# Expert layers and gate logits in plain fp32 matmuls, in place of three products of split parts

## The chip, the cores and the metric

The kernel runs on one core of a Trainium2 chip, in one launch. The metric is the device time of an execution in microseconds (us); lower is better. Three runs of the kernel before took 1864.84, 1866.02 and 1855.45 us.

## The reference

One pre-norm transformer block in fp32 over 8 sequences of 1024 tokens, width 256. The attention has 16 heads of 16 and a small gate on the attention rows; the second half is a mixture of experts. Cut to what matters here:

```python
x = L0_attn_x                                    # (8, 1024, 256)
x = x + attention(layernorm(x))                  # causal, 16 heads, rows scaled by a small gate
h = layernorm(x).reshape(-1, 256)
logits = h @ gate_w.T                            # 8 experts
scores = sigmoid(logits)                         # 2 of 4 groups, then 2 of 8 experts per token
ew = chosen weights, normalised, times 2.5       # (tokens, 8)
u = silu(einsum('td,efd->tef', h, w1)) * einsum('td,efd->tef', h, w3)   # 8 experts, 128 wide
y = einsum('tef,edf,te->td', u, w2, ew)
shared = (silu(h @ shared_gate_w.T) * (h @ shared_up_w.T)) @ shared_down_w.T   # 256 wide
x = x + y + shared
```

## The kernel before

**Order of the work.** The host side of the kernel contains a planner, `plan_work` (class `Plan`), that lists every piece of work as an item with an engine, an assumed cost in ns, a due time, the items it needs, and the PSUM banks it takes and frees. `Plan.run` is a list scheduler: engine by engine it takes the ready item with the earliest due time (a change of TensorE's tiling costs extra), and what it writes down is the order of instructions on each of the five engines. Inside `build`, every engine then walks its own list (`all_work`), with semaphores for the waits. So assumed costs and dependences decide the order everywhere, and no engine looks ahead at run time. Where the planner sees TensorE idle for 500 ns or more while a PV sum is open, `keep_busy` (L802) adds bf16 matmuls of zeros.

**Items.** For each batch of 1024 tokens: layer norm and projections (AT, AQ, AV), row maxima of the logits (M on TensorE, MR on VectorE, L1473 and L1476), scores (QK, L1864), exponentials (EX on ScalarE, L1294), the causal mask (MK on GpSimd, L1118), sums with the values (PV, L1884), then the second half in four quarters of 256 tokens: output projection (CW, L1893), residual and layer norm, transposes (CT), gate logits (CG), routing. All batches run software-pipelined: the second half of one batch lies beside the attention of the next.

**The expert layers.** They come in units. A dense unit (EU, HT, ED) of a quarter runs two of the 128-wide blocks over 128 tokens, as 512 columns: the two shared blocks of each quarter of batches 0 to 6 take two units each (56 units), and in the last batch all ten blocks run densely, ten units a quarter (40 units): 96 dense units. In batches 0 to 6 the experts' tokens are scattered to DRAM into rows by expert and run as 72 pair units: two tiles of 128 tokens, each with the weights of its own expert, whose column is read from a register (256 columns each). One unit is a chain over three engines:

- EU on PE (`expert_up`, L1994): x2 transposed (stationary) times the gate and up weights (moving), summed over two halves of 128 rows;
- ET on ACT (tanh, L1357), EP and EM on DVE (silu and product, L1728, L1740, L1744);
- HT on PE (`turn_h`, L2004): two 128x128 transposes;
- HH on ACT (`expert_high`, L1372): the transposed h from PSUM, rounded to fp32r, into `h_hi`;
- HL on DVE (`expert_low`, L1755): h minus `h_hi`, into `h_lo`;
- ED on PE (`expert_down`, L2025): h times the down weights, 256 columns, two products a unit.

**Split precision.** A product of these layers is three fp32r matmuls: high by high, low weight by high x, high weight by low x. A gate logit (CG, `logits`, L1916) is built the same way from `x2h`, `x2l`, `gw_hi`, `gw_lo`. The parts of x come from ACT (CH, XH: L1315, L1324) and DVE (CU, XO: L1518, L1525); those of the weights are made once, between 112 and 219 us, by ACT (WH, L1393) and GpSimd (WP, L1180) from six chunks of 640 KB that are loaded one after the other into the later `xnb` buffer (WF). The other fp32 products (CW, AQ, AV, PV) are plain fp32 matmuls; each of those shows in the trace as two MATMUL records, each with a weight load of its own.

```python
for t, cs, to in work:                       # expert_up
    for k in range(KE):
        for j, (x, w) in enumerate(((x2h, w13_hi), (x2h, w13_lo), (x2l, w13_hi))):
            last = mm(bank(item)[:, to], x[:, buf, k, t * P:(t + 1) * P], w[:, k, cs],
                      start=(k == 0 and j == 0), stop=(k == KE - 1 and j == 2))
```

Of the kernel before, what the change touches and what calls it, by code (L numbers as in the profile page):

```python
# [147 lines left out]
UPRIGHT = [False for _ in UNITS]  # L148
# [128 lines left out]
def plan_work():  # L277
# [134 lines left out]
    def expert(n, q, u, due, ready, last_of_bank=True):  # L412
        z = UNIT_NO[n, q, u]
        two = UNITS[z - 2] if z > 1 else ()
        free = [("ED",) + two] if z > 1 else []
        add("PE", ("EU", n, q, u), 1490 if q == QS or UPRIGHT[z] else 1350, due, ready + [("ET",) + two], 1, FULL)
        add("ACT", ("ET", n, q, u), 390, due + 700, [("EU", n, q, u)] + ([("HL" if UPRIGHT[z - 2] else "HT",) + two] if z > 1 else []))
# [4 lines left out]
        if UPRIGHT[z]:  # L422
            add("ACT", ("HH", n, q, u), 390, due + 1500, [("EM", n, q, u)] + free)
            add("DVE", ("HL", n, q, u), 420, due + 1500, [("HH", n, q, u)])
        else:
            add("PE", ("HT", n, q, u), 280, due + 1500, [("EM", n, q, u)] + free, 1, FULL)
            add("ACT", ("HH", n, q, u), 390, due + 2000, [("HT", n, q, u)] + free)
            add("DVE", ("HL", n, q, u), 420, due + 2000, [("HH", n, q, u)], frees=(("HT", n, q, u), None))
        add("PE", ("ED", n, q, u), 700, due + 2500, [("HL", n, q, u)], int(q == QS or u == 0), FULL)

    def quarter(n, q):
# [22 lines left out]
        for i in range(QT):  # L454
            add("ACT", ("CN", n, q, i), 390, pre + 11000, [("CK", n, q), ("SX", n - 1, 2 * TILES - 1)] + (
                [("WP", FFN_CHUNKS - 1)] if n == 0 else []))
# [11 lines left out]
        for i in range(quarter_units(n)):  # L468
            expert(n, q, i, begin + i * 3000, low + [("WP", FFN_CHUNKS - 1)])
# [17 lines left out]
    def pair(n, u):  # L487
# [6 lines left out]
        add("ACT", ("XH", n, u), 600, due - 2000, [("XT", n, u)])  # L494
        add("DVE", ("XO", n, u), 690, due - 2000, [("XH", n, u)], frees=(("XT", n, u), None))
        expert(n, QS, u, due, [("XO", n, u), ("RO", n, ROUTE[n].index("columns"))])
# [77 lines left out]
def build(nc, ins, out):  # L574
# [3 lines left out]
    with ExitStack() as ctx:  # L578
# [6 lines left out]
        def dram(name, shape, dt=F32):  # L585
# [12 lines left out]
        w13_hi = sb("w13_hi", [P, KE, BLOCKS * 2 * F], F32R)  # L598
        w13_lo = sb("w13_lo", [P, KE, BLOCKS * 2 * F], F32R)
        w2_hi = sb("w2_hi", [P, BLOCKS * E], F32R)  # L600
        w2_lo = sb("w2_lo", [P, BLOCKS * E], F32R)
        logits_t = sb("logits_t", [P, Q])
        gw = logits_t[:, 0:KE * EXPERTS].rearrange("p (k e) -> p k e", e=EXPERTS)
        gw_hi = sb("gw_hi", [P, KE, EXPERTS], F32R)
        gw_lo = sb("gw_lo", [P, KE, EXPERTS], F32R)
# [55 lines left out]
        x2h = sb("x2h", [P, 2, KE, Q], F32R)  # L661
        x2l = sb("x2l", [P, 2, KE, Q], F32R)
# [28 lines left out]
        h_hi = sb("h_hi", [P, 2, Q], F32R)  # L691
        h_lo = sb("h_lo", [P, 2, Q], F32R)
# [9 lines left out]
        wf_in, wf_hi, wf_lo = sem("wf_in"), sem("wf_hi"), sem("wf_lo")  # L702
        gw_split, const_set, ones_set = sem("gw_split"), sem("const_set"), sem("ones_set")
# [18 lines left out]
        ct_full, c_hi, cg_full, cg_tanh, cj_full, route, px_full = (sem(n) for n in ("ct_full", "c_hi", "cg_full", "cg_tanh", "cj_full", "route", "px_full"))  # L722
        eu_full, e_tanh, e_gate, ht_full, h_high, h_split, ed_full = (
            sem(n) for n in ("eu_full", "e_tanh", "e_gate", "ht_full", "h_high", "h_split", "ed_full"))
        r_st, xs_ld, y_ld, r_ld, out_st = ([sem(f"{n}{i}") for i in range(2)] for n in ("r_st", "xs_ld", "y_ld", "r_ld", "out_st"))
        xs_clear = [sem(f"xs_clear{i}") for i in range(2)]
        xs_st, xt_full, xs_hi, ys_st, y_scaled, y_one, y_mix = (
            sem(n) for n in ("xs_st", "xt_full", "xs_hi", "ys_st", "y_scaled", "y_one", "y_mix"))
# [24 lines left out]
        def turned(z):  # L753

            return z + 1 - sum(UPRIGHT[:z + 1])

        def upright(z):

            return sum(UPRIGHT[:z + 1])

        def gates_ups(n, q, u):

            both = bank(("EU", n, q, u))
            if UPRIGHT[UNIT_NO[n, q, u]]:
                return both[:, 0:Q].rearrange("p (t f) -> p t f", t=QT), both[:, Q:].rearrange("p (t f) -> p t f", t=QT)
            both = both.rearrange("p (t c) -> p t c", t=QT)
            return both[:, :, 0:F], both[:, :, F:]

        def high_of(n, c, v):
# [3 lines left out]
            place = xs[:, v % 2, :, :] if c == 0 else (x1[:, v % 2, :, :], x2h[:, v % 2, :, :].bitcast(F32))[v // 2]  # L773
            return place.rearrange("p t e -> p (t e)").bitcast(F32R)

        def low_of(n, c, v):
            if n or c == 0 and v == 0:
                return ql[:]
            place = (None, yab[:, 0, :, :], yab[:, 1, :, :], rr[:])[v] if c == 0 else (
                x2l[:, 0, :, :].bitcast(F32), x2l[:, 1, :, :].bitcast(F32), oc[:], lb[:])[v]  # L780
# [31 lines left out]
        wf_raw = xnb[:].rearrange("p t e -> p (t e)")[:, 0:BLOCKS * F]  # L812

        def ffn_halves(i):
            if i < 4:
                w, k = divmod(i, KE)
                return tuple(x[:, k, :].rearrange("p (b w f) -> p b w f", w=2, f=F)[:, :, w, :] for x in (w13_hi, w13_lo)) + (
                    wf_raw.rearrange("p (b f) -> p b f", f=F),)
            cs = slice((i - 4) * BLOCKS // 2 * E, ((i - 4) * BLOCKS // 2 + BLOCKS // 2) * E)
            return w2_hi[:, cs], w2_lo[:, cs], wf_raw  # L820

        @block.sync
        def _(sp):
# [36 lines left out]
            def load_constants(item):  # L860
# [5 lines left out]
                sp.dma_start(gw, ins["gate_w"].rearrange("(k p) n -> p k n", p=P)).then_inc(wc_in, 16)  # L866
# [134 lines left out]
            def load_ffn(item, i):  # L1001
                if i:
                    sp.wait_ge(wf_lo, i)
                    fence(sp)
                sp.dma_start(wf_raw, ins["wf"][i]).then_inc(wf_in, 16)
# [9 lines left out]
        def _(pool):  # L1015
# [158 lines left out]
            def split_ffn(item, i):  # L1174
                if i == 0:
                    pool.wait_ge(gw_split, 1)
                    nc.gpsimd.tensor_tensor(gw_lo[:], gw, gw_hi[:], ALU.subtract).then_inc(gw_split, 1)
                pool.wait_ge(wf_hi, i + 1)
                hi, lo, raw = ffn_halves(i)
                nc.gpsimd.tensor_tensor(lo, raw, hi, ALU.subtract).then_inc(wf_lo, 1)  # L1180

# [3 lines left out]
                                    "CB": mix_one, "CC": mix_two,  # L1185
# [882 lines left out]
```

## Time and profile before

| | us |
|---|---|
| median of three runs | 1864.84 |
| the three runs | 1864.84, 1866.02, 1855.45 |
| the profiled execution's own time | 1859.44 |
| span of the profiled execution | 1857.7 |

The mean granted clock of TensorE in the profiled execution is 0.96 of full speed. In the rows below, times are us unless marked ns. PE is TensorE's matmuls, PEld its weight loads, DVE VectorE, ACT ScalarE, POOL GpSimd; L1994 is line 1994 of the kernel. Records of neighbouring matmuls overlap, since a matmul is fed while the one before it drains, so a record's length is not the time between two of them; in the chain of waits the pieces don't overlap.

### The profile page before, as it was taken

The page shows a single profiled execution, that of the slowest core. Times are in us where ns is not written, and L with a number is a line of the kernel's source. Part 1 is how long each engine was busy: PE and PEld are TensorE (multiplying, and loading weights), DVE is VectorE, ACT ScalarE, POOL GpSimd, SP SyncE. Part 2 cuts the span into 40 slices and gives each one's busy share as a digit, 9 for nine tenths or more (in the row PEclk, how much of TensorE's full clock was granted, in tenths as well). Part 3 has the DMA queues.
Part 4 walks back from the last instruction along what each step waited for, and adds up shares of the span by engine and source line. Part 5 has one row for each costly group of instructions (what it writes and reads, how often), then busy time and mean ns, then how long its engine had stood idle before and what let it go on. Part 6 is the DMA issues. An engine that isn't in the chain of part 4 may idle for free.

```text
span 1857.7 us, 36373 instructions
## 1 busy us (share of the span) xinstructions
PE 1685.1 (91%) x12802; PEld 996.9 (54%) x12802; DVE 1294.3 (70%) x2528; ACT 1081.8 (58%) x1808; POOL 771.5 (42%) x1126
## 2 busy tenths in 40 slices
PE   6898889888998999999998889999998889998899
PEld 3444345434643565555554456555664556665677
DVE  4777667866686677777687657867687557863566
ACT  3567646655556555675547655476556665667432
POOL 4424512542236221632228752352207772166740
PEclk9699999989999899999999889999999999999899
DMA  5565644643345343644546654544524763346430
GB/s 158 154 198 184 183 142 140 190 119 104 104 129 155 107 106 113 180 106 126 150 115 178 195 169 125 152 129 122 152 82 146 224 180 112 106 150 195 132 102 12
DMA packets 192722, 261.36 MB, mean 141 GB/s; under 512 B 19617, under 2 KB 127265, under 8 KB 192545
## 3 DMA queue, kind: packets, MB, share of 16 engines
q1 hardware_dynamic: 181792, 229.67, 42.6%
q0 software_dynamic: 10752, 29.37, 5.4%
q8 instruction: 105, 1.72, 0.4%
q14 instruction: 73, 0.59, 0.1%
HBM read 130.98 MB, written 127.40 MB: 139 GB/s over the span
## 4 chain that ended last, share of the span: by engine, by line
PE 48%; DVE 12%; DMA 11%; ACT 9%; POOL 8%; issue 8%; SPq 4%; POOLq 0%; DVEq 0%; ACTq 0%
PE ps_all L1994 11%; PE ps_all L1884 8%; DVE mx L1476 7%; PE ps_all L2025 5%; ACT probs L1294 5%; PE ps_all L1832 4%; PE ps_all L1864 4%; DMA qk_s<-ql 4%; PE ps_all L1816 3%; PE ps_all L1802 3%; PE ps_all L1893 3%; POOL yab L1159 2%; POOL xs_s L1148 2%; PE ps_all L2004 2%; PE ps_all L1916 1%
## 5 line engine op out<-in xcount | busy, mean ns | idle before, releaser
L1476 DVE TENSOR_REDUCE mx<-ps_all 128x2 f32<-128x1024 f32 (+2 forms) x640 | 618.0, 1005 | 127.8 <-PE ps_all L1832 75.5
L1294 ACT ACTIVATE probs<-ps_all 128x1024 f32<-128x1024 f32 x576 | 569.8, 1026 | 216.2 <-PE ps_all L1864 214.2
L1884 PE MATMUL ps_all<-probs,vaug 128*32 128x512 f32 (+3 forms) x3072 | 321.6, 517 | 32.4 <-POOL probs L1118 29.3
L1832 PE MATMUL ps_all<-k_st,q_st 63*128 63x512 f32 (+3 forms) x1536 | 300.5, 422 | 55.4 <-ACT probs L1294 28.1
L1118 POOL TENSOR_SCALAR_AFFINE_SELECT probs<-probs 128x512 f32<-128x512 f32 x256 | 161.5, 646 | 420.1 <-ACT probs L1294 419.3
L1864 PE MATMUL ps_all<-q_st,k_st 64*128 64x512 f32 (+3 forms) x1536 | 261.9, 400 | 25.4 <-ACT probs L1294 12.9
L1832 PEld LDWEIGHTS ps_all<-k_st,q_st 63*128 63x128 f32 x1536 | 151.1, 194 | 172.5 <-ACT probs L1294 60.9
L1864 PEld LDWEIGHTS ps_all<-q_st,k_st 64*128 64x128 f32 x1536 | 129.8, 191 | 158.8 <-issue 83.2
L1728 DVE SCALAR_TENSOR_TENSOR act_t<-act_t,ps_all 128x256 f32<-128x256 f32 x168 | 70.1, 419 | 159.6 <-ACT act_t L1357 159.2
L1994 PE MATMUL ps_all<-w_hi,x2h 128*128 128x512 f32 (+1 forms) x480 | 169.7, 354 | 9.4 <-issue 4.9
L1994 PE MATMUL ps_all<-w_lo,x2h 128*128 128x512 f32 (+1 forms) x480 | 158.8, 331 | 0.0
L1994 PE MATMUL ps_all<-w_hi,x2l 128*128 128x512 f32 (+1 forms) x480 | 158.5, 330 | 0.0
L1357 ACT ACTIVATE act_t<-ps_all 128x256 f32<-128x256 f32 x168 | 64.5, 386 | 154.2 <-PE ps_all L1994 140.5
L1884 PEld LDWEIGHTS ps_all<-probs,vaug 128*32 128x32 f32 x3072 | 72.0, 111 | 144.8 <-issue 80.6
L1148 POOL DMA_INDIRECT xs_s<-xnb,slot_u x112 | 111.3, 994 | 64.9 <-issue 35.8
L1159 POOL DMA_INDIRECT yab<-ys_s,slot_u x112 | 108.1, 966 | 52.4 <-issue 26.5
L1839 PE MATMUL ps_all<-bars 64*128 64x64 bf16 x2048 | 121.9, 200 | 0.0
L2025 PE MATMUL ps_all<-w_hi,h_hi 128*128 128x256 f32 (+1 forms) x336 | 110.5, 329 | 4.2 <-DVE h_lo L1755 3.6
L1994 PEld LDWEIGHTS ps_all<-w_hi,x2h 128*128 128x128 f32 x480 | 92.7, 193 | 30.5 <-issue 21.5
L1372 ACT CAST h_hi<-ps_all 128x256 fp32r<-128x256 f32 x168 | 60.7, 375 | 76.4 <-PE ps_all L2004 76.2
L1755 DVE TENSOR_TENSOR h_lo<-ps_all,h_hi 128x256 fp32r<-128x256 f32 x168 | 69.5, 419 | 43.9 <-ACT h_hi L1372 43.7
L1127 POOL TENSOR_TENSOR oc<-oc,lb 128x512 f32<-128x512 f32 x32 | 41.0, 1281 | 138.3 <-DMA x<-in_x 138.3
(195 smaller groups left out, 2942.3 us busy)
## 6 DMA issues: line engine op xcount, KB each, us to landing
qk_s<-qh SPq DMA_DIRECT2D x116, 256.0 KB
q_st<-qk_s SPq DMA_DIRECT2D x128, 192.0 KB, 3.6
k_st<-qk_s SPq DMA_DIRECT2D x128, 192.0 KB, 4.6
xs<-xs_s SPq DMA_DIRECT2D x72, 256.0 KB
ys_s<-ysb SPq DMA_DIRECT2D x72, 256.0 KB
o_s<-o_sb SPq DMA_DIRECT2D x64, 256.0 KB
qk_s<-ql SPq DMA_DIRECT2D x57, 256.0 KB
xs_s<-ysb SPq DMA_DIRECT2D x20, 512.0 KB, 6.0
```

What stands on the lines that cost most here:

```text
L1118: last = nc.gpsimd.affine_select(out=block, in_=block, compare_op=ALU.is_ge, fill=0.0, base=0, pattern=[[0, GROUP], [1, P]], channel_multi ...
L1148: nc.gpsimd.indirect_dma_start(xs_s[i % 2], bass.IndirectOffsetOnAxis(ap=slot_u[:, n % 4, a, t:t + 1], axis=0), xnb[:, t, :], None).then_i ...
L1159: nc.gpsimd.indirect_dma_start(yab[:, t % 2, a, :], None, ys_s[SET_OF[n] % 2], bass.IndirectOffsetOnAxis(ap=slot_u[:, n % 4, a, t:t + 1], ...
L1294: nc.scalar.activation(to, of, ACT.Exp, scale=DH ** -0.5).then_inc(freed[release[item][0]], 1)
L1476: last = nc.vector.tensor_reduce(to[:, :, p, qt % QPC], both[:, :, at:at + keys], X_AXIS, ALU.max)
L1728: nc.vector.scalar_tensor_tensor(out=a, in0=a, scalar=1.0, in1=gates, op0=ALU.add, op1=ALU.mult).then_inc(e_gate, 1)
L1832: last = mm(bank(item, j)[:, to:to + keys], q_st[r, q_half(n, g, c), p, qt % QPC * P:(qt % QPC + 1) * P], k_st[r, k_half(n, g, kc), p, 0:k ...
L1839: last = mm(bank(item, j)[:, end:end + P // 2], bars[r, h, 1, :], bars[r, h, 0, lo:lo + P // 2], start=False, stop=(h == 1))
L1864: last = mm(bank(item, j)[:, to:to + cols], k_st[r, k_half(n, g, kt // QPC), a, kt % QPC * P:(kt % QPC + 1) * P], q_st[r, q_half(n, g, c), ...
L1884: last = mm(bank(first)[32 * h:32 * h + 32, q0 - c * CHUNK:], vaug[:, kt, g, h * VW:h * VW + 32], probs[:, s % 2, h, at:at + cols], start= ...
L1994: last = mm(bank(item)[:, to], x[:, buf, k, t * P:(t + 1) * P], w[:, k, cs], start=(k == 0 and j == 0), stop=(k == KE - 1 and j == 2))
L2025: last = mm(bank(first)[:, t * E:(t + 1) * E], h[:, z % 2, i * P:(i + 1) * P], w[:, cs], start=(item == first and i == 0 and j == 0), stop ...
```

## The change

Each product becomes one fp32 matmul: `w13`, `w2`, `gw`, `x2t` and `h_t` are fp32 tiles in place of high and low ones. HL, CU and XO on DVE and WH and WP are gone; HH, CH and XH stay as plain copies on ACT and free the PSUM bank themselves. The six weight chunks are loaded straight into place, with no wait between them. The planner's costs of EU, ED and CG are new, and so the order on every engine is worked out anew. The unused variant `UPRIGHT` goes; the first batch's low query and key parts, which lay in `x2l`, get a buffer of their own. The core of the diff:

```diff
-        add("PE", ("EU", n, q, u), 1490 if q == QS or UPRIGHT[z] else 1350, due, ready + [("ET",) + two], 1, FULL)
+        add("PE", ("EU", n, q, u), 1760, due, ready + [("ET",) + two], 1, FULL)
...
-            add("ACT", ("HH", n, q, u), 390, due + 2000, [("HT", n, q, u)] + free)
-            add("DVE", ("HL", n, q, u), 420, due + 2000, [("HH", n, q, u)], frees=(("HT", n, q, u), None))
-        add("PE", ("ED", n, q, u), 700, due + 2500, [("HL", n, q, u)], int(q == QS or u == 0), FULL)
+        add("ACT", ("HH", n, q, u), 390, due + 2000, [("HT", n, q, u)] + free, frees=(("HT", n, q, u), None))
+        add("PE", ("ED", n, q, u), 900, due + 2500, [("HH", n, q, u)], int(q == QS or u == 0), FULL)
...
-            add("ACT", ("CH", n, q, i), 380, pre + 11000, [("CT", n, q, i)])
-            add("DVE", ("CU", n, q, i), 430, pre + 11000, [("CH", n, q, i)], frees=(("CT", n, q, i), None))
-        low = [("CU", n, q, i) for i in range(QT)]
-        add("PE", ("CG", n, q), 750, pre + 14000, low, 1, FULL)
+            add("ACT", ("CH", n, q, i), 380, pre + 11000, [("CT", n, q, i)], frees=(("CT", n, q, i), None))
+        turned = [("CH", n, q, i) for i in range(QT)]
+        add("PE", ("CG", n, q), 880, pre + 14000, turned, 1, FULL)
...
-        add("ACT", ("XH", n, u), 600, due - 2000, [("XT", n, u)])
-        add("DVE", ("XO", n, u), 690, due - 2000, [("XH", n, u)], frees=(("XT", n, u), None))
+        add("ACT", ("XH", n, u), 600, due - 2000, [("XT", n, u)], frees=(("XT", n, u), None))
...
-        add("SP", ("WF", i), ISSUE, begin, [("WP", i - 1)], lands=5500, early=begin)
-        add("ACT", ("WH", i), 1300, begin + 6000, [("WF", i), ("WC",)])
-        add("POOL", ("WP", i), 2900, begin + 8000, [("WH", i)])
+        add("SP", ("WF", i), ISSUE, begin, [("WC",)], lands=5500, early=begin)
...
-                    for t, (xx, w) in enumerate(((x2h, gw_hi), (x2h, gw_lo), (x2l, gw_hi))):
-                        last = mm(bank(item)[0:EXPERTS, 0:Q], w[:, k, :], xx[:, buf, k, :],
-                                  start=(k == 0 and t == 0), stop=(k == KE - 1 and t == 2))
+                    last = mm(bank(item)[0:EXPERTS, 0:Q], gw[:, k, :], x2t[:, buf, k, :], start=(k == 0), stop=(k == KE - 1))
...
-                        for j, (x, w) in enumerate(((x2h, w13_hi), (x2h, w13_lo), (x2l, w13_hi))):
-                            last = mm(bank(item)[:, to], x[:, buf, k, t * P:(t + 1) * P], w[:, k, cs],
-                                      start=(k == 0 and j == 0), stop=(k == KE - 1 and j == 2))
+                        last = mm(bank(item)[:, to], x2t[:, buf, k, t * P:(t + 1) * P], w13[:, k, cs], start=(k == 0), stop=(k == KE - 1))
...
-                    for j, (h, w) in enumerate(((h_hi, w2_hi), (h_hi, w2_lo), (h_lo, w2_hi))):
-                        last = mm(bank(first)[:, t * E:(t + 1) * E], h[:, z % 2, i * P:(i + 1) * P], w[:, cs],
...
+                    last = mm(bank(first)[:, t * E:(t + 1) * E], h_t[:, z % 2, i * P:(i + 1) * P], w2[:, cs],
+                              start=(item == first and i == 0), stop=(q == QS or u >= quarter_units(n) - QT and i == 1), skip_group_check=True)
```

On PE, at the end of the program before (last units of batch 7; 512 columns are EU, 256 columns ED, `act_t` the transpose HT):

```order
L2004 MATMUL ps_all<-ident,act_t 128x128 x2
L1994 MATMUL ps_all<-w_hi,x2h 128x512
L1994 MATMUL ps_all<-w_lo,x2h 128x512
L1994 MATMUL ps_all<-w_hi,x2l 128x512
L1994 MATMUL ps_all<-w_hi,x2h 128x512
L1994 MATMUL ps_all<-w_lo,x2h 128x512
L1994 MATMUL ps_all<-w_hi,x2l 128x512
L2025 MATMUL ps_all<-w_hi,h_hi 128x256
L2025 MATMUL ps_all<-w_lo,h_hi 128x256
L2025 MATMUL ps_all<-w_hi,h_lo 128x256
L2025 MATMUL ps_all<-w_hi,h_hi 128x256
L2025 MATMUL ps_all<-w_lo,h_hi 128x256
```

Now, on PE at the same place (L1895 is EU, L1919 ED, L1904 HT; a row's x2 are two products):

```order
L1904 MATMUL ps_all<-ident,act_t 128x128 x2
L1895 MATMUL ps_all<-w,x2t 128x512 x2
L1919 MATMUL ps_all<-w,h_t 128x256 x2
L1895 MATMUL ps_all<-w,x2t 128x512 x2
L1904 MATMUL ps_all<-ident,act_t 128x128 x2
L1895 MATMUL ps_all<-w,x2t 128x512 x2
L1919 MATMUL ps_all<-w,h_t 128x256 x2
L1904 MATMUL ps_all<-ident,act_t 128x128 x2
L1919 MATMUL ps_all<-w,h_t 128x256 x2
```

Six matmuls of EU became two products and six of ED two; units still follow one another with nothing else between them, and the last ones are interleaved a little differently.

On DVE at the end of the program before (L1728 is EP, L1740 EM, L1755 HL, L1761 the last addition to x):

```order
L1755 TENSOR_TENSOR h_lo<-ps_all,h_hi 128x256
L1728 SCALAR_TENSOR_TENSOR act_t<-act_t,ps_all 128x256
L1740 SCALAR_TENSOR_TENSOR act_t<-act_t,rank,ps_all 128x128 x2
L1755 TENSOR_TENSOR h_lo<-ps_all,h_hi 128x256
L1728 SCALAR_TENSOR_TENSOR act_t<-act_t,ps_all 128x256
L1740 SCALAR_TENSOR_TENSOR act_t<-act_t,rank,ps_all 128x128 x2
L1755 TENSOR_TENSOR h_lo<-ps_all,h_hi 128x256 x2
L1761 TENSOR_TENSOR x<-ps_all,x 128x512
```

Now, on DVE at the same place (L1654 is EP, L1666 EM, L1677 the last addition):

```order
L1654 SCALAR_TENSOR_TENSOR act_t<-act_t,ps_all 128x256
L1666 SCALAR_TENSOR_TENSOR act_t<-act_t,rank,ps_all 128x128 x2
L1654 SCALAR_TENSOR_TENSOR act_t<-act_t,ps_all 128x256
L1666 SCALAR_TENSOR_TENSOR act_t<-act_t,rank,ps_all 128x128 x2
L1677 TENSOR_TENSOR x<-ps_all,x 128x512
```

The subtraction between HH and ED is gone, and DVE keeps EP and EM of each unit.

On PE, a pair unit in the middle of the program before (ISA and REGISTER_ALU work out the column of the expert's weights):

```order
L1994 ISA
L1994 MATMUL ps_all<-w_hi,x2h 128x256
L1994 REGISTER_ALU
L1994 MATMUL ps_all<-w_lo,x2h 128x256
L1994 MATMUL ps_all<-w_hi,x2l 128x256
L1994 ISA
L1994 MATMUL ps_all<-w_hi,x2h 128x256
```

Now, on PE, a pair unit's four products:

```order
L1895 MATMUL ps_all<-w,x2t 128x256
L1895 ISA
L1895 MATMUL ps_all<-w,x2t 128x256
L1895 ISA
L1895 MATMUL ps_all<-w,x2t 128x256
L1895 ISA
L1895 MATMUL ps_all<-w,x2t 128x256
```

Of twelve matmuls four products are left, with one register instruction each.

## Rows read from the trace of the kernel before

**Rows 1.** Page: the span, each engine's busy time, and shares of the chain.

```profile
span 1857.7 us, 36373 instructions
...
PE 1685.1 (91%) x12802; PEld 996.9 (54%) x12802; DVE 1294.3 (70%) x2528; ACT 1081.8 (58%) x1808; POOL 771.5 (42%) x1126
...
PE 48%; DVE 12%; DMA 11%; ACT 9%; POOL 8%; issue 8%; SPq 4%; POOLq 0%; DVEq 0%; ACTq 0%
PE ps_all L1994 11%; PE ps_all L1884 8%; DVE mx L1476 7%; PE ps_all L2025 5%; ACT probs L1294 5%; PE ps_all L1832 4%; PE ps_all L1864 4%; DMA qk_s<-ql 4%; PE ps_all L1816 3%; PE ps_all L1802 3%; PE ps_all L1893 3%; POOL yab L1159 2%; POOL xs_s L1148 2%; PE ps_all L2004 2%; PE ps_all L1916 1%
```

**Rows 2.** Chain of waits, 1800 to 1858 us: start, length, piece.

```profile
by line: PE ps_all L1994 49.6%; PE ps_all L2025 23.4%; PE ps_all L2004 7.6%; PE ps_all L1916 3.8%; PE ps_all L1893 3.0%; DVE x L1761 1.2%; DVE act_t L1740 1.1%; PE ps_all L1901 0.8%; DVE x2l L1518 0.8%; DVE h_lo L1755 0.8%; PE ps_all L1923 
...
1813.42 0.86 PE ps_all L1893 x4
...
1836.56 1.38 PE ps_all L1994 x6
...
1840.25 0.69 PE ps_all L2025 x6
...
1852.79 0.43 DVE h_lo L1755
```

**Rows 3.** Chain of waits, 1556 to 1600 us.

```profile
1580.01 1.73 PE ps_all L1893 x8
1581.74 0.72 PE ps_all L2025 x6
...
1597.50 1.41 PE ps_all L1994 x12
1598.91 0.70 PE ps_all L2025 x6
```

**Rows 4.** Chain of waits, 1316 to 1340 us.

```profile
1316.61 1.72 PE ps_all L1816 x4
```

**Rows 5.** Chain of waits, 110 to 225 us.

```profile
175.36 0.86 ACT w_hi L1393
```

**Rows 6.** Groups of DVE by form: operands, count, busy us, mean ns, idle before.

```profile
L1476 DVE TENSOR_REDUCE mx<-ps_all 128x2 f32<-128x1024 f32 x384 | 460.6, 1220 | 109.4 <-PE ps_all L1832 75.5 <-PE ps_all L1839 32.2 <-issue 0.5
...
L1755 DVE TENSOR_TENSOR h_lo<-ps_all,h_hi 128x256 fp32r<-128x256 f32 x168 | 69.5, 419 | 43.9 <-ACT h_hi L1372 43.7
...
L1525 DVE TENSOR_TENSOR x2l<-ps_all,x2h 128x512 fp32r<-128x512 f32 x72 | 48.8, 684 | 25.4 <-ACT x2h L1324 25.0
...
L1518 DVE TENSOR_TENSOR x2l<-ps_all,x2h 128x256 fp32r<-128x256 f32 x64 | 24.9, 418 | 14.3 <-ACT x2h L1315 14.0
```

**Rows 7.** Waits: who waited for whom, us in total, times, longest.

```profile
PEld ps_all L1832 <- DVE mx L1476: 39.5, 72, 2.1
...
PEld ps_all L1864 <- DVE mx L1476: 32.0, 53, 1.2
...
PE ps_all L1832 <- DVE mx L1476: 13.5, 37, 1.1
```

**Rows 8.** Source view of L1180, the weights' low parts on POOL.

```profile
L1180 POOL TENSOR_TENSOR w_lo<-xnb,w_hi x6: 2904/2912/2932, 115.2 to 215.8; 128x1280 fp32r<-128x1280 f32 x6
```

**Rows 9.** Windows: stretch, us, PE, PEld, DVE, ACT, POOL busy, granted clock, DMA, GB/s.

```profile
800.00:1000.00 200.00, 190.42 (x1529) 110.21 (x1525) 154.54 (x297) 120.63 (x196) 65.77 (x95) 1.00 0.45 130
1000.00:1200.00 200.00, 183.34 (x1389) 108.43 (x1388) 136.79 (x261) 119.34 (x213) 101.36 (x147) 0.95 0.57 164
```

**Rows 10.** Groups of PE weight loads, by form.

```profile
L1994 PEld LDWEIGHTS ps_all<-w_lo,x2h 128*128 128x128 f32 x480 | 93.0, 194 | 5.6
...
L1893 PEld LDWEIGHTS ps_all<-wo,oc 128*128 128x128 f32 x256 | 45.1, 190 | 10.2 <-issue 5.0
```

**Rows 11.** Windows, whole span, weight loads and matmuls of L1994, then L2025, then L1916.

```profile
0.00:1858.00 1858.00, 274.44 (x1440) 214.90 (x1440) 0.96 0.48 141
...
0.00:1858.00 1858.00, 159.71 (x1008) 134.46 (x1008) 0.96 0.48 141
...
0.00:1858.00 1858.00, 31.87 (x192) 15.95 (x192) 0.96 0.48 141
```

More of the change, by code:

```diff
@@ L147 @@
 UNIT_NO = {unit: z for z, unit in enumerate(UNITS)}
-UPRIGHT = [False for _ in UNITS]
 def look_of(n, q, u=0):
@@ L415, in expert @@
         free = [("ED",) + two] if z > 1 else []
-        add("PE", ("EU", n, q, u), 1490 if q == QS or UPRIGHT[z] else 1350, due, ready + [("ET",) + two], 1, FULL)
-        add("ACT", ("ET", n, q, u), 390, due + 700, [("EU", n, q, u)] + ([("HL" if UPRIGHT[z - 2] else "HT",) + two] if z > 1 else []))
+        add("PE", ("EU", n, q, u), 1760, due, ready + [("ET",) + two], 1, FULL)
+        add("ACT", ("ET", n, q, u), 390, due + 700, [("EU", n, q, u)] + ([("HT",) + two] if z > 1 else []))
         add("DVE", ("EP", n, q, u), 420, due + 1000, [("ET", n, q, u)])
@@ L421, in expert @@
             [("EP", n, q, u)] + ([("RO", n, (q + 1) * DENSE_OPS - 1)] if weighted else []), frees=(("EU", n, q, u), None))
[L422 to L426, printed above, removed]
-            add("ACT", ("HH", n, q, u), 390, due + 2000, [("HT", n, q, u)] + free)
-            add("DVE", ("HL", n, q, u), 420, due + 2000, [("HH", n, q, u)], frees=(("HT", n, q, u), None))
-        add("PE", ("ED", n, q, u), 700, due + 2500, [("HL", n, q, u)], int(q == QS or u == 0), FULL)
+        add("PE", ("HT", n, q, u), 280, due + 1500, [("EM", n, q, u)] + free, 1, FULL)
+        add("ACT", ("HH", n, q, u), 390, due + 2000, [("HT", n, q, u)] + free, frees=(("HT", n, q, u), None))
+        add("PE", ("ED", n, q, u), 900, due + 2500, [("HH", n, q, u)], int(q == QS or u == 0), FULL)
     def quarter(n, q):
@@ L660, in build @@
         xnb = sb("xnb", [P, TILES, E])
-        x2h = sb("x2h", [P, 2, KE, Q], F32R)
-        x2l = sb("x2l", [P, 2, KE, Q], F32R)
+        x2t = sb("x2t", [P, 2, KE, Q])
+        first_low = sb("first_low", [P, 2, KE, Q])
         st_c = sb("st_c", [P, QT, 6])
@@ L690, in build @@
         act_t = sb("act_t", [P, 2, Q])
-        h_hi = sb("h_hi", [P, 2, Q], F32R)
-        h_lo = sb("h_lo", [P, 2, Q], F32R)
+        h_t = sb("h_t", [P, 2, Q])
         xs = sb("xs", [P, 2, QT, E])
@@ L772, in high_of @@
                 return qh[:, v % 2, :]
-            place = xs[:, v % 2, :, :] if c == 0 else (x1[:, v % 2, :, :], x2h[:, v % 2, :, :].bitcast(F32))[v // 2]
+            place = xs[:, v % 2, :, :] if c == 0 else (x1[:, v % 2, :, :], x2t[:, v % 2, :, :])[v // 2]
             return place.rearrange("p t e -> p (t e)").bitcast(F32R)
@@ L810, in build, with ffn_chunk @@
         block = ctx.enter_context(nc.Block())
-        wf_raw = xnb[:].rearrange("p t e -> p (t e)")[:, 0:BLOCKS * F]
-        def ffn_halves(i):
-            if i < 4:
+        def ffn_chunk(i):
+            if i < 2 * KE:
                 w, k = divmod(i, KE)
[L817 to L820, printed above, removed]
+                return w13[:, k, :].rearrange("p (b w f) -> p b w f", w=2, f=F)[:, :, w, :]
+            return w2[:, (i - 2 * KE) * BLOCKS // 2 * E:(i - 2 * KE + 1) * BLOCKS // 2 * E]
         @block.sync
@@ L1902, in turn_x2 @@
                 last.then_inc(ct_full, 1)
-            def parts(w_hi, w_lo, x_hi, x_lo):
-                return ((w_hi, x_hi), (w_lo, x_hi), (w_hi, x_lo))
             def logits(item, n, q):
@@ L1973, in expert_up @@
                 elif u == 0:
-                    b, v = release["CU", n, q, QT - 1]
+                    b, v = release["CH", n, q, QT - 1]
                     wait_freed(b, v)
                 own_banks(item)
-                if UPRIGHT[UNIT_NO[n, q, u]]:
-                    for i in range(2):
-                        cs = slice((first_block(u) * 2 + i) * F, (first_block(u) * 2 + i + 1) * F)
-                        for k in range(KE):
-                            for j, (x, w) in enumerate(((x2h, w13_hi), (x2h, w13_lo), (x2l, w13_hi))):
-                                last = mm(bank(item)[:, i * Q:(i + 1) * Q], w[:, k, cs], x[:, buf, k, :],
-                                          start=(k == 0 and j == 0), stop=(k == KE - 1 and j == 2))
-                    last.then_inc(eu_full, 1)
-                    return
                 if q == QS:
@@ L1992, in expert_up @@
                     for k in range(KE):
-                        for j, (x, w) in enumerate(((x2h, w13_hi), (x2h, w13_lo), (x2l, w13_hi))):
-                            last = mm(bank(item)[:, to], x[:, buf, k, t * P:(t + 1) * P], w[:, k, cs],
-                                      start=(k == 0 and j == 0), stop=(k == KE - 1 and j == 2))
+                        last = mm(bank(item)[:, to], x2t[:, buf, k, t * P:(t + 1) * P], w13[:, k, cs], start=(k == 0), stop=(k == KE - 1))
                 last.then_inc(eu_full, 1)
@@ L2008, in expert_down @@
                 z = UNIT_NO[n, q, u]
-                if UPRIGHT[z]:
-                    pe.wait_ge(h_split, upright(z))
-                else:
-                    b, v = release["HL", n, q, u]
-                    wait_freed(b, v)
+                b, v = release["HH", n, q, u]
+                wait_freed(b, v)
                 first = item if q == QS else ("ED", n, q, 0)
```

151 lines of the change are left out of this document (43 added, 108 removed).

## The prediction

> **What bounds the kernel now.** I read the page first: busy times, then the shares of the chain that ended last [rows 1]. PE is busy 91% of the span, DVE 70%, ACT 58%. The 91% can't be taken as a price, since records of neighbouring matmuls overlap; the chain can, as its pieces don't. There PE holds 48%, and of that the lines of this change hold 11% (L1994, EU), 5% (L2025, ED) and 1% (L1916, gate logits): 17% of 1857.7, or 316 us. DVE holds 12%, of which 7% is the row maxima, not the expert layers. So the expert matmuls are on the path almost wherever they stand. Second view, the chain in the last 58 us [rows 2]: there EU, ED and gate logits hold 49.6 + 23.4 + 3.8 = 76.8%, with unit behind unit on PE and hardly anything else on the path until the last unit. Third, chain pieces at the full clock, for prices [rows 2 to 4]. Fourth, what DVE does for the split [rows 6] and how long PE waits for DVE [rows 7].
>
> **Price of a product.** A piece of the chain goes from one start to the next, so it is the time that PE is held.
> - EU of a dense unit, six fp32r matmuls of 512 columns: 1.38 [rows 2]. The new EU has two fp32 products of 512 columns with a 128-wide stationary operand. The trace has that very shape in L1816 (queries and keys): two products, four records, 1.72 [rows 4]. +0.34.
> - EU of a pair, twelve fp32r of 256 columns: 1.41. Four fp32 products of 256 columns are the eight records of L1893: 1.73 [rows 3]. +0.32.
> - ED, six fp32r of 256 columns: 0.69. Two fp32 products of 256 are four records of L1893: 0.86 [rows 2]. +0.17.
> - Gate logits, six of 256 columns: taken as ED, +0.17; the trace has no fp32 product with only 8 stationary columns. Ends: 0 (if the narrow load helps as much) to twice that; on 32 pieces 0 to 11, taken 5.
>
> So an fp32 product costs two matmuls, each at about twice the time of an fp32r one of the same columns: 4 for 3, less a little because the fp32r ones run slightly above their column time. The Trainium skill, FP8 and Floating Point Precision, TensorE Precision Notes, says that true fp32 takes four passes through the array. Against three passes of the split that would be a factor of 1.333, and with it the addition on the path below would be 105 in place of 76, the forecast 1942. The rows measure 0.86 to 0.69 and 1.72 to 1.38, a factor of 1.246, and the measurement decides.
>
> **Sum over the program.** 96 dense EU x 0.34 = 32.6; 72 pair EU x 0.32 = 23.0; 168 ED x 0.17 = 28.6; 32 logits x 0.17 = 5.4: +89.6, on 96 x 1.38 + 72 x 1.41 + 168 x 0.69 + 32 x 0.69 = 372 before, so +24.1%. On the path lie 316 of these 372 (85%): +76. Were the order kept, the old path with its new weights would be a path of the new program, and the end could not come before it.
>
> **What goes from the path.** The pieces of h_lo and x2l on DVE and the weights' split on ACT: 25 pieces in the chain, 12.3 us together; the first is ACT's at 175.36, 0.86 [rows 5], the last h_lo at 1852.79, 0.43 [rows 2]. -12. That is all the shorter unit is worth directly: elsewhere the handover was already covered by other PE work.
>
> **What goes beside the path.** DVE loses 69.5 + 48.8 + 24.9 = 143 us of 1294, 11% [rows 1, 6]. Who gains? PE's matmuls and loads of maxima and scores wait 39.5 + 32.0 + 13.5 = 85 us for the row maxima on DVE [rows 7]. With nothing to measure it by, I bound it: 0 if those waits are for the maxima's own length, -85 if all were queueing behind the split. I take 11% of 85, the share of DVE's work that goes: -10. The maxima themselves don't change, so the lower end is the nearer one.
>
> **Costed at nothing.** POOL loses six passes of 2.91 us, 17.5 in all, between 115 and 219 us [rows 8]; POOL is busy 42% and nothing of it stands in the chain, while ACT's single piece is counted above. Ends: 0 to -17.5. HH, CH and XH on ACT keep their length. The six chunk loads lose their wait on POOL; their issue order on SP is unchanged, and the first EU waits for them as before. If the smaller pieces of 512 bytes that they now write are slow, EU's first wait on PE would hold everything that stands behind it there; the split before ran until 219 us [rows 8], and nothing waits for the six loads earlier than that, so 0.
>
> **The order.** It is new on every engine, but the units stand beside the same stretches of attention: after the last PV product 42 units' EU stood before, 40 now. The planner inserts 103 matmuls of zeros in place of 152, so it finds PE idle less often. I take 0 for it and allow 15 either way, from the 11 us between the fastest and the slowest run before and no better yardstick.
>
> **Sum.** 1859.44 (the profiled execution's own time) + 76 - 12 - 10 = 1913. That execution is 5.4 below the median of the three runs, so I predict 1915.
>
> **Rivals.**
> 1. Everything lands on the path. PE is so nearly the bound that its idle time can't absorb the rest, and relief on DVE brings nothing: 1859 + 90 = 1949. For it: 91% busy, and 85% of the expert work is already on the path. Against it: 12 us of pieces do go, and PE does wait for others.
> 2. Half of the waits for DVE go: 1859 + 76 - 12 - 42 = 1881. For it: VectorE is the second engine at 70%, and h_lo and x2l wait in its queue between maxima. Against it: the maxima's own pieces of 1.22 us, 384 of them, fill DVE [rows 6].
> 3. Faster. DVE's queue is what holds PE in the steady stretches, the row maxima being released late behind x2l and h_lo: then all 85 us of waits go, and with the 17.5 of POOL that delay masks the end is 1859 + 76 - 12 - 85 - 17 = 1821. It decides from a relief of 64 us on. Against it: in 800 to 1000 us PE was busy 190 of 200, DVE 155 [rows 9].
> 4. Weight loads hold PE, not columns. 2640 loads of these lines become 1760, since fp32 loads twice per product (256 records for the 128 products of L1893 [rows 10]). A third of their 215 + 134 + 16 = 365 us goes [rows 11], 122, and 84% of it on the path: about 1757. Against it: six matmuls of 512 columns take 1.38 and six of 256 take 0.69, with the same loads, so columns set the pace [rows 2]. The Trainium skill, Perfetto Trace Analysis, Identifying the Most-Contended Engine, says to judge TensorE by the busy share of its weight loads and not of its matmuls; by that rule PE stands at 54% [rows 1] and this change relieves it. The rows on spacing speak against it here.
> 5. The clock rises. The granted clock was 0.95 in 1000 to 1200 us and 1.00 in 800 to 1000, where PE was busier [rows 9]. If a busier PE held 1.00 throughout in place of 0.96, up to 4% of PE's 48% of the chain, 36 us, would come back: 1877. I see no row where more matmul time alone brought it, and leave it inside the range.
>
> **How the numbers follow.** Chances: forecast (1890 to 1935) 0.57; rival 1 (1935 to 1965) 0.22; rivals 2 and 5 (1865 to 1890) 0.16; rival 3 0.03; rival 4 0.02. The range leaves out the upper edge of rival 1 and the lower parts of 2 and 5: 1875 to 1957. A measurement of this kernel can tell about 1% from no change, so within 1% is 1846 to 1883 around the median: the greater part of rivals 2 and 5, and of 3 and 4 nothing: 0.10. Faster: rivals 3 and 4 and a remainder, 0.04. Slower: 0.86.
>
> **What would show it.** Right, if after: the EU pieces of the chain are 1.72 (dense) and 1.73 (pair), ED 0.86; the last 58 us before become about 68 with the same chain on PE; DVE busy falls by some 140 to about 1150 while its share of the chain loses only a point; PE's waits for the row maxima shrink by a tenth or so. The steps are wrong each by itself: the price, if a dense EU is not near 1.72; the path share, if the span grows by less than 55 or more than 90 with those prices; the relief, if the waits on the maxima halve. The prediction is wrong as a whole if the time is below 1875.

## The result and the profile after

The changed kernel takes 1908.63 us (median of 10 runs, 1902.59 to 1912.14) against 1864.59 for the kernel before (10 runs). The ratio is 1.0239, with a 95% interval of 1.0217 to 1.0260: 44 us slower, where 50 were forecast (1915) in a range of 1875 to 1957. The profiled execution has a span of 1911.1 us. Its page, in the columns of [rows 1]:

```profile
span 1911.1 us, 33764 instructions
...
PE 1749.8 (92%) x11873; PEld 942.1 (49%) x11873; DVE 1173.4 (61%) x2224; ACT 1075.9 (56%) x1801; POOL 749.1 (39%) x1119
...
PE 56%; ACT 11%; DMA 9%; POOL 8%; issue 7%; DVE 7%; SPq 2%; POOLq 0%; DVEq 0%; ACTq 0%
PE ps_all L1895 13%; PE ps_all L1800 9%; PE ps_all L1919 6%; ACT probs L1250 6%; PE ps_all L1748 5%; PE ps_all L1780 5%; DVE mx L1414 4%; PE ps_all L1732 4%; PE ps_all L1718 3%; DMA qk_s<-ql 3%; PE ps_all L1809 2%; POOL yab L1127 2%; DMA yab<-ys_s,slot_u 2%; PE ps_all L1828 2%; PE ps_all L1904 2%
```

Compare with [rows 1]. PE is busy 65 us more, with 929 matmul records fewer and 55 us less of weight loads. DVE is busy 121 us less, where some 140 were forecast: its records overlap too, so the 143 us of the three groups that go were not all time of their own. PE's share of the chain rose from 48 to 56%. DVE's fell from 12 to 7%, where the prediction expected it to lose only a point. EU, ED and gate logits hold 13 + 6 + 2 = 21% of the chain, 17% before.

The chain of waits at the end of the program, 1850 to 1911 us, answers to [rows 2]:

```profile
by line: PE ps_all L1895 50.0%; PE ps_all L1919 30.6%; PE ps_all L1904 6.7%; PE ps_all L1809 2.8%; PE ps_all L1828 1.7%; ACT h_t L1319 1.2%; DVE x L1677 1.1%; ACT x2t L1271 0.8%; ACT act_t L1309 0.6%; issue 0.5%; PE ps_all L1834 0.4%
...
1874.61 1.03 PE ps_all L1828 x4
...
1896.99 1.72 PE ps_all L1895 x4
1898.71 0.86 PE ps_all L1919 x4
```

The prices are those forecast: a dense EU holds PE for 1.72 us (1.38 before), an ED for 0.86 (0.69 before), and the whole end of the program is again unit behind unit on PE. From the start of the twentieth EU from the end it takes 67.8 us, 56.2 before; 68 for 58 was forecast. The gate's logits, the one shape with no row before, took 1.03 in a piece that begins with an idle PE. A pair's EU took the 1.73 forecast too, in the chain of 560 to 620 us:

```profile
616.18 1.73 PE ps_all L1895 x8
```

PE's waits for the row maxima, the view of [rows 7]:

```profile
PEld ps_all L1748 <- DVE mx L1414: 35.1, 63, 3.6
...
PEld ps_all L1780 <- DVE mx L1414: 31.6, 46, 2.0
...
PE ps_all L1748 <- DVE mx L1414: 12.3, 27, 3.3
```

They are 79 us where they were 85, although DVE has 121 us less to do; and the fourth row of the view, PE's matmuls of scores, rose from 3.9 to 6.7. VectorE's time turns up as idle time at another place: EP (L1728 before, L1654 now) waits 310 us for ACT, 159 before.

```profile
DVE act_t L1728 <- ACT act_t L1357: 159.2, 117, 5.8
...
DVE act_t L1654 <- ACT act_t L1309: 310.1, 153, 15.0
```

### The profile page after: what moved, and what is told of

The parts are those of the page before. It is cut to its first block, busy times and chain, and to the rows that moved or that the text cites. A ratio compares the mean times of both kernels' runs of the same rounds, so it can differ in the third digit from the quotient of the medians.

```text
span 1911.1 us, 33764 instructions
## 1 busy us (share of the span) xinstructions
PE 1749.8 (92%) x11873; PEld 942.1 (49%) x11873; DVE 1173.4 (61%) x2224; ACT 1075.9 (56%) x1801; POOL 749.1 (39%) x1119
## 4 chain that ended last, share of the span: by engine, by line
PE 56%; ACT 11%; DMA 9%; POOL 8%; issue 7%; DVE 7%; SPq 2%; POOLq 0%; DVEq 0%; ACTq 0%
PE ps_all L1895 13%; PE ps_all L1800 9%; PE ps_all L1919 6%; ACT probs L1250 6%; PE ps_all L1748 5%; PE ps_all L1780 5%; DVE mx L1414 4%; PE ps_all L1732 4%; PE ps_all L1718 3%; DMA qk_s<-ql 3%; PE ps_all L1809 2%; POOL yab L1127 2%; DMA yab<-ys_s,slot_u 2%; PE ps_all L1828 2%; PE ps_all L1904 2%
## 5 line engine op out<-in xcount | busy, mean ns | idle before, releaser
L1800 PE MATMUL ps_all<-probs,vaug 128*32 128x512 f32 (+3 forms) x3072 | 325.8, 522 | 31.2 <-POOL probs L1086 26.4
L1895 PE MATMUL ps_all<-w,x2t 128*128 128x512 f32 (+1 forms) x960 | 326.7, 478 | 11.8 <-issue 7.0
L1780 PE MATMUL ps_all<-q_st,k_st 64*128 64x512 f32 (+3 forms) x1536 | 257.1, 394 | 24.1 <-ACT probs L1250 11.8
L1654 DVE SCALAR_TENSOR_TENSOR act_t<-act_t,ps_all 128x256 f32<-128x256 f32 x168 | 70.6, 421 | 310.2 <-ACT act_t L1309 310.1
L1895 PEld LDWEIGHTS ps_all<-w,x2t 128*128 128x128 f32 x960 | 173.1, 191 | 104.0 <-issue 87.4
L1919 PE MATMUL ps_all<-w,h_t 128*128 128x256 f32 (+1 forms) x672 | 178.4, 393 | 3.7 <-ACT h_t L1319 2.8
L1919 PEld LDWEIGHTS ps_all<-w,h_t 128*128 128x128 f32 x672 | 121.8, 191 | 56.2 <-issue 37.1
L1755 PE MATMUL ps_all<-bars 64*128 64x64 bf16 x2048 | 121.0, 199 | 0.0
L1718 PE MATMUL ps_all<-wvd,xt 128*128 128x384 f32 x256 | 98.1, 509 | 1.4 <-DVE ql L1375 0.6
L1411 DVE TENSOR_REDUCE mx<-ps_all 128x4 f32<-128x1024 f32 x64 | 78.0, 1219 | 34.0 <-PE ps_all L1755 33.7
L1319 ACT COPY h_t<-ps_all 128x256 f32<-128x256 f32 x168 | 60.8, 375 | 66.0 <-PE ps_all L1904 65.7
L1375 DVE SCALAR_TENSOR_TENSOR ql<-ps_all,bqk,qh 128x512 fp32r<-128x512 f32 x57 | 42.7, 749 | 78.2 <-ACT qh L1174 50.5
```

Of the source, the lines that this page charges most:

```text
L1718: last = mm(bank(item)[:, 0:E + DP], xt[:, k, tt * P:(tt + 1) * P], wvd[:, k, :], start=(k == 0), stop=(k == KE - 1))
L1755: last = mm(bank(item, j)[:, end:end + P // 2], bars[r, h, 1, :], bars[r, h, 0, lo:lo + P // 2], start=False, stop=(h == 1))
L1780: last = mm(bank(item, j)[:, to:to + cols], k_st[r, k_half(n, g, kt // QPC), a, kt % QPC * P:(kt % QPC + 1) * P], q_st[r, q_half(n, g, c), ...
L1800: last = mm(bank(first)[32 * h:32 * h + 32, q0 - c * CHUNK:], vaug[:, kt, g, h * VW:h * VW + 32], probs[:, s % 2, h, at:at + cols], start= ...
L1895: last = mm(bank(item)[:, to], x2t[:, buf, k, t * P:(t + 1) * P], w13[:, k, cs], start=(k == 0), stop=(k == KE - 1))
L1919: last = mm(bank(first)[:, t * E:(t + 1) * E], h_t[:, z % 2, i * P:(i + 1) * P], w2[:, cs], start=(item == first and i == 0), stop=(q == Q ...
```

## The experiments

Two theories stood against each other at the start. Theory A is the prediction's: most of the 90 us that PE gets goes to the path, and what comes back comes from the subtractions that go. Theory B: PE's own waits absorb half of the 90 us, and the subtractions were worth nothing. Both give the measured time. Theory C, that the new order gave time back, gives it too. Each ratio below is to the kernel before on the same chip, whose medians were 1863.1 to 1865.0, and differences in us are between a run's median and that median.

### Only the products, with the order worked out anew

```diff
-        add("PE", ("EU", n, q, u), 1490 if q == QS or UPRIGHT[z] else 1350, due, ...
+        add("PE", ("EU", n, q, u), 1760, due, ...
...
-                        for j, (x, w) in enumerate(((x2h, w13_hi), (x2h, w13_lo), (x2l, w13_hi))):
...
+                        last = mm(bank(item)[:, to], x2h[:, buf, k, t * P:(t + 1) * P], w13_hi[:, k, cs], start=(k == 0), stop=(k == KE - 1))
```

ED and the gate's logits are treated alike, and the tiles of the high parts are fp32.

> The kernel before with fp32 products on PE and the new costs, but with everything else of the split kept: the low parts of x and h are still subtracted on DVE, with ED waiting for them, and the weights are still split; the low parts are then not used. Theory A (PE's added 90 us go to the path at 85%, and what came back in the change came from the low parts' work): 1864.6 + 76 = 1940 us, 1930 at the least. Theory B (PE's own waits absorb half of the added time, the low parts were worth nothing): 1910, as the changed kernel. Theory C (the new order gave time back): near 1910 too, as costs and so the order are new here.

Measured: 1957.0 us, ratio 1.0503 (1.0471 to 1.0536), 92 us more. Theory B falls. But A had said 76; the run seems to say that all of PE's 90 us shows. The runs in the old order show that this reading doesn't hold: nearly half of the 92 us is the order's.

### No low parts of x and h

```diff
-            add("ACT", ("HH", n, q, u), 390, due + 2000, [("HT", n, q, u)] + free)
-            add("DVE", ("HL", n, q, u), 420, due + 2000, [("HH", n, q, u)], frees=(("HT", n, q, u), None))
+            add("ACT", ("HH", n, q, u), 390, due + 2000, [("HT", n, q, u)] + free, frees=(("HT", n, q, u), None))
...
-                    for j, (h, w) in enumerate(((h_hi, w2_hi), (h_hi, w2_lo), (h_lo, w2_hi))):
+                    for j, (h, w) in enumerate(((h_hi, w2_hi), (h_hi, w2_lo), (h_hi, w2_hi))):
```

> The kernel before without the low parts of x and h on DVE (h_lo, both x2l); the third product of each group reads the high part again, so PE's work is the same in time, and the output lacks the low part of x and h. The weights' split stays. Theory A: the low parts are worth 22 to 32 us, so 1833 to 1843. Theory B: nothing, 1860 to 1867.

As the third product reads the high part again, high by high is added twice, and the block's results are not those of the reference; the units are the same.

Measured: 1844.1, ratio 0.9885 (0.9850 to 0.9919), 21 us less, just short of A's 22. The subtractions were worth something, with their new order: A holds against B.

### The changed kernel in the old order

The planner gets the items and costs of the kernel before; CU, XO, HL, WH and WP emit nothing, and CH, XH and HH free the banks in their place. So every instruction that both kernels have stands in the place that it had.

```diff
+    release |= {(to,) + item[1:]: release[item] for item in list(release)
+                for of, to in (("CU", "CH"), ("XO", "XH"), ("HL", "HH")) if item[0] == of}
...
-                steps[item[0]](item, *item[1:])
+                if item[0] not in ("CU", "XO", "HL", "WH", "WP"):
+                    steps[item[0]](item, *item[1:])
```

> The changed kernel's instructions in the order of the kernel before on every engine: the planner is fed the old items and costs, and the items that are gone emit nothing. The prediction said that in the old order the end could not come before the old path with its new weights: 1859 + 76 - 12 = 1923, about 1928 beside the medians. Theory A: 1910 to 1930. Theory B: 1910 or a little less. Theory C (the new order gave back the time): at least 1925.

Measured: 1914.2, ratio 1.0263 (1.0230 to 1.0295), 49 us more. Theory C falls as the explanation: the new order is worth 5 us here (49 against 44), within the intervals. The run also lies under the prediction's bound: in the old order the end was not to come before 1859 + 76 - 12 = 1923, and this profiled execution took 1914.89. So the 76 was too large, or something else gave time back; the last section comes to the granted clock, which is 0.965 here and was 0.960. Its waits for the row maxima are 82.5 us, with all of the subtractions gone:

```profile
PEld ps_all L1762 <- DVE mx L1428: 38.0, 68, 2.0
...
PEld ps_all L1794 <- DVE mx L1428: 31.1, 47, 2.2
PE ps_all L1762 <- DVE mx L1428: 13.4, 36, 1.1
```

### Four products, with the order worked out anew

```diff
-                        for j, (x, w) in enumerate(((x2h, w13_hi), (x2h, w13_lo), (x2l, w13_hi))):
+                        for j, (x, w) in enumerate(((x2h, w13_hi), (x2h, w13_lo), (x2l, w13_hi), (x2l, w13_lo))):
```

> The kernel before with a fourth fp32r product in each group, low x by low weight, the planner's costs of EU, ED and CG raised by a third: 124 us more on PE by 372 / 3, nothing else changed. Theory A (85% of it shows): 1864.6 + 105 = 1970. Theory B (half shows): 1927.

Measured: 1994.4, ratio 1.0706 (1.0673 to 1.0739), 129 us more for 124 of PE's time. Again more than the whole of what PE got shows, in an order of its own.

### Recounting the path

The share of the path had been taken by time: 316 us of chain pieces of 372 us of work, 85%. But a piece of the chain also holds what stretches it, the first matmul after a wait and stretches at a lower clock. Counted by matmul records in the chain of the kernel before, 996 of 1440 of EU, 738 of 1008 of ED and 180 of 192 of the logits lie on it (the whole chain has 1008 and 744, which makes 1 us more): EU 0.69 x 55.6 = 38, ED 0.73 x 28.6 = 21, logits 0.94 x 5.4 = 5, together 64 us, 72% of the 90. The count takes every product at its length at the full clock, also those that stand in a stretch at the lower one. From here on theory A has this share. Its rival, theory F, is that PE's time shows in full whatever the order.

### Only the products, in the old order

The same instructions as in the first run, with the old costs, so that the planner returns the old order.

> The kernel before with fp32 products on PE, in its own old order (old costs), low parts and the weights' split kept on DVE, ACT and GpSimd but not used. Theory A (a path of the old order, counted by matmul records: 996 of 1440 EU, 738 of 1008 ED and 180 of 192 logits records lie in the old chain, so 38 + 21 + 5 = 64 us): 1865 + 64 = 1929, at least 1925. Theory F (all added PE time shows, whatever the order): 1865 + 90 = 1955.

Measured: 1925.6, ratio 1.0348 (1.0300 to 1.0396), 62 us more, against 64 by the recount and 90 by theory F.

### No low parts, in the old order

The edit of the second run on the emitted instructions alone; the planner keeps the items.

> Split products without the low parts of x and h on DVE (the third product reads the high part again, so the output lacks them), in the old order on every engine; the weights' split stays. Theory A (what goes is what lay in the old chain): 1865 - 11 = 1854. Theory F (the relief is the same in any order): 1844, as with the order worked out anew.

Measured: 1849.0, ratio 0.9921 (0.9890 to 0.9952), 15 us less. It lies between A (11) and F (20), and the interval, 9 to 20, holds both: not settled.

### The weights' split kept

The edit, beside the changed kernel:

```diff
+        add("ACT", ("WH", i), 1300, begin + 6000, [("WF", i), ("WC",)])
+        add("POOL", ("WP", i), 2900, begin + 8000, [("WH", i)])
```

> The changed kernel, its fp32 products and new costs, with no low parts of x and h, but with the weights still split on ACT and GpSimd (the low parts of the weights are not used) and so the six loads one after the other. Theory A (the split of the weights is worth its one chain piece): 1909 to 1914. Theory S (the split of the weights holds back masks and loads, and its end is a good part of the 48 us between fp32 products alone and the whole change): 1925 to 1935.

Measured: 1923.0, ratio 1.0319 (1.0281 to 1.0357), 59 us more than before and 15 above the changed kernel. That is between the theories, 2 us under S; and as the planner's items differ, it is an order of its own.

### The changed kernel with the old costs

The logits' cost (CG) goes back to 750 with these two:

```diff
-        add("PE", ("EU", n, q, u), 1760, due, ready + [("ET",) + two], 1, FULL)
+        add("PE", ("EU", n, q, u), 1490 if q == QS else 1350, due, ready + [("ET",) + two], 1, FULL)
...
-        add("PE", ("ED", n, q, u), 900, due + 2500, [("HH", n, q, u)], int(q == QS or u == 0), FULL)
+        add("PE", ("ED", n, q, u), 700, due + 2500, [("HH", n, q, u)], int(q == QS or u == 0), FULL)
```

> The changed kernel with the old costs of EU, ED and CG in the planner, and so another order, nothing else. Theory A (order is worth little either way): 1900 to 1918. Theory O (an order made with wrong costs is a worse one, and the new costs saved time): 1920 or more.

Measured: 1920.6, ratio 1.0297 (1.0260 to 1.0333), 57 us more than before. Three orders of the same instructions (this one, the old one, the changed kernel's) cost 57, 49 and 44 us: theory A was too narrow by little, and O's lower end was just reached.

### The weights' split kept, in the old order

> fp32 products, no low parts of x and h, the weights still split (their low parts not used), all in the order of the kernel before. Beside the changed kernel in that order (1914) it differs by the weights' split alone. Theory A (the split is worth nothing): 1909 to 1917. Theory S (it is worth the 14 us between the run with the split kept and the changed kernel): 1925 to 1930.

Measured: 1921.9, ratio 1.0312 (1.0286 to 1.0338), 59 us more. It differs from the changed kernel in the old order (49) by the split, and the waits between the loads that come with it, alone: 10 us, with intervals that touch. It lies between the theories: the split of the weights seems to be worth more than its one piece of 0.86 us [rows 5] and less than the 15 us of the run in another order.

### Two products

```diff
-                        for j, (x, w) in enumerate(((x2h, w13_hi), (x2h, w13_lo), (x2l, w13_hi))):
+                        for j, (x, w) in enumerate(((x2h, w13_hi), (x2h, w13_lo))):
...
-                    for j, (h, w) in enumerate(((h_hi, w2_hi), (h_hi, w2_lo), (h_lo, w2_hi))):
+                    for j, (h, w) in enumerate(((h_hi, w2_hi), (h_hi, w2_lo))):
```

> The kernel before with two products in the expert layers, high by high and low weight by high x: the third, with the low part of x and of h, is left out, and with it both subtractions there (HL, XO); the gate logits keep all three. The planner's costs of EU and ED are two thirds. PE has 350 / 3 = 117 us less. Theory A (72% of PE's time is on the path, and 8 us of the subtractions): 1864 - 84 - 8 = 1772. Theory F (all of PE's time, and the 21 of the low parts): 1726.

Measured: 1787.2, ratio 0.9593 (0.9561 to 0.9626), 76 us less. This is faster than both kernels, with x and h rounded to fp32r in the expert layers. With 117 us less on PE it gave less than the recounted share of 84 with 8 more. Three things differ that can hold it back, and no run separates them: the order is worked out anew, the granted clock is lower (0.949 on average, 0.960 before), and other engines hold more of the chain, as the page shows, where PE's share is 46% and ACT's 13%:

```profile
PE 46%; DMA 13%; ACT 13%; DVE 10%; issue 7%; POOL 6%; SPq 5%; POOLq 0%; ACTq 0%; DVEq 0%
```

### The kernel before, with the new costs

The costs of EU, ED and CG alone are changed, as in the first run. The order on every engine is that of the first run, and the instructions are those of the kernel before, but for `keep_busy`, which adds 117 matmuls of zeros in place of 152.

> The kernel before with the new costs of EU, ED and CG in the planner, which are wrong for it: another order and nothing else. Theory N (an order's luck is worth some 10 to 30 us): anywhere in 1850 to 1895, but away from 1864 by 5 or more. Theory O (only a wrong cost harms): 1875 or more.

Measured: 1907.6, ratio 1.0237 (1.0211 to 1.0264): 44 us slower by nothing but the order and those matmuls. That is beyond theory N's range, and O's bound holds. The page:

```profile
span 1909.4 us, 36297 instructions
...
PE 1689.1 (88%) x12767; PEld 1001.5 (52%) x12767; DVE 1296.1 (68%) x2528; ACT 1082.2 (57%) x1808; POOL 768.9 (40%) x1126
```

PE's busy time is that of [rows 1] within 4 us; its idle time is 1909 - 1689 = 220 us, 173 before, and the granted clock is 0.950 in place of 0.960. So the first run's 92 us were this order's 44 and 48 for the products. Why a planner that takes the units for longer than they are puts together an order with 47 us more of idle PE was not traced further. Nor is it only the wrong cost that harms: in the first and the fourth run the costs were right for the instructions, and both were some 30 to 40 us slower than the same instructions in the old order.

### Four products, in the old order

> Four split products in each group, low parts as before, in the order of the kernel before. Theory A (path counted by records, 72% of 124 us): 1864 + 89 = 1953. Theory F (all of it shows in any order, as with the order worked out anew, 1994): 1988 to 1994.

Measured: 1954.9, ratio 1.0505 (1.0475 to 1.0536), 92 us more, 38 less than with its order worked out anew. Of 124 us of PE's time 74% (71 to 81%) shows, against 72% by the recount and 85% by time.

## Why the prediction came out as it did

The steps in the old order, one after the other, lead from the kernel before to the changed one:

| step | forecast, us | run that measures it | measured, us |
|---|---|---|---|
| fp32 products on PE, on the path | +76 | products alone, old order | +62 (56 to 74) |
| low parts of x and h go | -11 on the path | weights' split kept, old order, less the line above | -3 |
| weights' split goes | -1 | changed kernel, old order, less the line above | -10 |
| relief on the waits for row maxima | -10 | in the two lines above | not seen |
| new order | 0, 15 either way | changed kernel, less the run in the old order | -5 |
| sum | +54 | | +44 |

The first line is clear of noise. The three others that were measured are each within the intervals of the two runs behind them; together, from 62 to 44, they are clear of them.

The prices were right: 1.72 and 0.86 stand in the chain as they were read from L1816 and L1893 before. The four passes of the Trainium skill (FP8 and Floating Point Precision, TensorE Precision Notes) would make a factor of 1.333 against three; the same rows measure 0.86 to 0.69, or 1.25, so this trace does not bear that factor out.

The term that failed is the +76 of the path. The products alone, in the old order, gave 62, and by the prediction's own sign (a span that grows by less than 55) the 53 us of the profiled span count against it too. Two readings explain it, and the runs don't fully settle between them.

The first is the path's share, "316 of these 372 (85%)": a chain piece's time is not its work. Counted by records it is 72%, which gave 64 us where 62 was measured, and 89 where the four products measured 92. With it the claim that the old path bounds the new time stands: 1859.4 + 64 - 12 = 1911, and the changed kernel in the old order took 1914.9 when it was profiled.

The second is the granted clock, rival 5, which the sum put at 0 because no row showed that more matmul time alone raises it. The runs in the old order are such rows:

```profile
core 0: 1857.7 us, clock 0.960
...
core 0: 1921.1 us, clock 0.972
```

The upper line is the kernel before, the lower one the products alone in its order. The trace grants either the full clock or half of it (2.4 or 1.2 GHz), so about 147 us of the span ran at the lower level before and 109 with the products. Over all runs the clock is 0.960 before, 0.968 with the products alone and with four products in the old order, 0.966 and 0.965 in the other two fp32 runs in that order, and 0.964 in the changed kernel. Its price can be read from the 35 runs of the kernel before that stand beside the experiments, from 1855.5 us at 0.966 to 1873.5 at 0.955: a straight line through them falls by 13 us for 0.010. By this estimate a clock 0.008 higher gave back some 11 us. At the old clock the products would then have cost some 73 us (76 by time, 64 by records) and four products some 103 (105 and 89).

The two traces can also be cut at the same matmuls, every 40 us of the kernel before. A fit of what each stretch grew by gives 0.89 us for each us that PE's products got and 0.43 for each us at the lower level; with four products 0.85 and 0.44. Without the clock the fit gives 0.67 and 0.76 for the products. Idle time lengthens a stretch and may lower the clock too (the order with 220 us of idle PE has 0.950), so this is support and no proof. It speaks for the second reading: the 85% was about right, and the clock was the term wrongly put at nothing. Then the recount's agreement is in part an accident. A run at an equal clock, which would decide it, is missing.

The relief was the other miss. PE's waits for the row maxima fell from 85 to 82.5 us in the same order, though DVE lost 120 us, and they are 84.5 with the products alone, where the subtractions stay. So they were hardly queueing behind the subtractions, the end that the prediction called the nearer one. What the low parts gave is of the size of their pieces in the chain: 3 us with fp32 products, 15 (9 to 20) with split ones, 11 counted. Whether these two differ can't be said within the intervals, some 9 us wide to either side for the products alone. The weights' split was put at its one piece and gave some 10 us, inside the bound of 17.5 that had been kept for the range; which of the masks behind it on GpSimd, or the loads, gave them was not traced.

The two sizes, 14 us too much for the products and some 9 us too much for what goes (22 forecast, 13 measured), stand against each other, so the sum is nearer than its terms. The order was put at 0, 15 either way. In the change it gave 5 us, but the run with nothing but new costs moved 44. The bound was too narrow, and that the range held is partly luck with this order.

Of the rivals, the first (all on the path, 1949) falls with the old order's 62 of 90, and some 73 at an equal clock. The second (half of the waits for DVE go) and the third (faster) fall with the waits, 85 to 79. The fourth (weight loads hold PE) falls: the loads' busy time fell from 997 to 942 us and the time rose. So the busy share of the weight loads, which the Trainium skill (Perfetto Trace Analysis, Identifying the Most-Contended Engine) names beside the share of peak FLOPs for judging how near TensorE is to its limit, moves the other way here. The fifth, a rising clock, did show, at about a third of its 36 us in the old order; in the changed kernel, 0.964 for 0.960, it is worth some 5 us by the same estimate.

## What to carry to other kernels

Price a matmul of another precision by start-to-start times of a row with the same shape in the same trace. For the part of it that reaches the end, take both the chain's time on the lines to be changed and the share of their records in it as bounds (85 and 72% here), and compare the granted clocks of the runs before choosing between them: a difference of 0.008 was worth about as much as the two bounds differ. What an engine off the path gave back here was nearer to what its pieces hold in the chain than to its share of busy time. Where a planner sets the order, run the new instructions in the old order and the old instructions in the new one: here the order alone moved the time by as much as the whole change did.
